# Blocks of x put into the rows of adj's loads, 44 loads in place of 81

**Profiler page.** The page is one execution under the profiler, slowest core; times in us unless marked ns, Lnnn a source line. Parts: engine busy times, 40 slices in busy tenths (PEclk is TensorE's granted clock), DMA queues, the critical chain, the costliest instruction groups (busy, mean ns, idle before and its releaser), DMA issues.

```text
span 134.4 us, 1355 instructions; the slowest of 8 cores (131.9 to 134.4 us)
## 1 busy us (share of the span) xinstructions
PE 106.6 (79%) x426; PEld 76.8 (57%) x426; DVE 95.4 (71%) x117; ACT 83.2 (62%) x102; POOL 0.7 (1%) x7
## 2 busy tenths in 40 slices
PE   0357785998789879897799997997788879899930
PEld 0124554676567657666567884665546556677920
DVE  0323385689959676877779886796777787799871
ACT  4431524857675754746588576657567488769951
POOL 2000000000000000000000000000000000000000
PEclk9999999599999999999999999999999999999996
DMA  4999999999999999999999999999999999992022
GB/s 102 221 241 316 360 307 327 339 357 335 307 339 318 350 296 355 307 337 333 333 325 320 348 328 310 362 324 330 316 305 282 321 343 326 307 272 109 5 80 78
DMA packets 12103, 38.88 MB, mean 289 GB/s; under 512 B 1344, under 2 KB 1600, under 8 KB 10304
## 3 DMA queue, kind: packets, MB, share of 16 engines
q1 hardware_dynamic: 12096, 38.80, 90.1%
HBM read 38.27 MB, written 0.52 MB: 289 GB/s over the span
## 4 chain that ended last, share of the span: by engine, by line
DMA 75%; PE 9%; DVE 4%; ACT 3%; SPq 3%; issue 2%; ACTq 0%; DVEq 0%
DMA raw<-adj 75%; PE acc L435 5%; ACT head L302 3%; PE tail L435 3%; SPq L218 3%; DVE rest L399 3%; PE rows L476 1%; DVE stats L339 1%; DVE last_t L407 0%; ACT normed L272 0%; ACT half_std L253 0%; ACTq L123 0%; DVE mean_var L343 0%; DVE rstd L370 0%; DVE inverse L354 0%
## 5 line engine op out<-in xcount | busy, mean ns | idle before, releaser
L399 DVE TENSOR_TENSOR rest<-raw,head 128x512 fp32r<-128x512 f32 (+3 forms) x65 | 77.3, 1207 | 30.3 <-ACT head L302 19.6
L302 ACT CAST head<-raw 128x512 fp32r<-128x512 f32 (+3 forms) x65 | 67.2, 1036 | 44.4 <-DMA raw<-adj 43.5
L435 PE MATMUL acc<-head,x_head 128*128 128x512 f32 x122 | 47.0, 446 | 22.3 <-ACT head L302 14.8
L435 PEld LDWEIGHTS acc<-head,x_head 128*128 128x128 f32 x122 | 22.1, 197 | 40.6 <-ACT head L302 31.1
L435 PE MATMUL acc<-head,x_rest 128*128 128x512 f32 x122 | 42.9, 413 | 0.0
L435 PE MATMUL acc<-rest,x_head 128*128 128x512 f32 x122 | 39.1, 407 | 0.0
L435 PEld LDWEIGHTS acc<-head,x_rest 128*128 128x128 f32 x122 | 24.5, 201 | 5.0
L435 PEld LDWEIGHTS acc<-rest,x_head 128*128 128x128 f32 x122 | 24.1, 197 | 5.6 <-DVE rest L399 0.2
L399 DVE TENSOR_TENSOR x_rest<-raw,x_head 128x512 fp32r<-128x512 f32 x16 | 11.0, 686 | 4.7 <-ACT x_head L302 4.7
L302 ACT CAST x_head<-raw 128x512 fp32r<-128x512 f32 x16 | 9.8, 614 | 2.0 <-DMA raw<-x 2.0
L435 PE MATMUL tail<-head,x_rest 128*128 128x256 f32 x12 | 2.7, 282 | 0.0
(11 more groups left out here) (29 smaller groups left out, 17.6 us busy)
## 6 DMA issues: line engine op xcount, KB each, us to landing
raw<-adj SPq DMA_DIRECT2D x14, 1024.0 KB, 21.1
raw<-adj SPq DMA_DIRECT2D x22, 512.0 KB, 17.7
raw<-adj SPq DMA_DIRECT2D x27, 256.0 KB, 12.7
raw<-x SPq DMA_DIRECT2D x16, 256.0 KB, 17.4
residual<-h SPq DMA_DIRECT2D x1, 512.0 KB, 11.2
out<-normed SPq DMA_DIRECT2D x2, 256.0 KB, 2.1
raw<-adj SPq DMA_DIRECT2D x2, 128.0 KB, 11.1
```

The lines of the kernel that those rows point to most:

```text
L302: nc.scalar.copy(head_of(load), raw_of(load)).then_inc(head_ready, 1)
L399: nc.vector.tensor_tensor(rest_of(load), raw_of(load), head_of(load).bitcast(fp32), ALU.subtract).then_inc(rest_ready, 1)
L435: last = nc.tensor.matmul(bank, x_part[:, (first + j) * F:(first + j + 1) * F], moving[:, j * width + cols.start:j * width + cols.stop], s ...
```

**Old kernel.**

| what | value |
|---|---|
| time, median of 3 runs | 136.22 us (136.09 to 137.08) |
| span of the profiled execution, slowest core | 134.4 us (all cores 131.9 to 134.4) |
| PE, DVE, ACT busy | 106.6, 95.4, 83.2 us |
| DMA | 12103 packets, 38.88 MB, mean 289 GB/s over the span |
| chain that ended last | DMA 75%, PE 9%, DVE 4%, ACT 3%, SP's queue 3% |

**Reference program.**

```python
x: (8192, 128) float32   adj: (8192, 8192) float32   h: (8192, 128) float32
ALPHA = 0.1
y = (1.0 - ALPHA) * (adj @ x) + ALPHA * h
out = _layernorm(x + y, axis=-1)    # (v - mean) / sqrt(var + 1e-5) over the 128 columns
```

**Patch.** Where a piece of adj holds rows of group 0, the block of x of the same k now stands ahead of it in the same rows, and one load brings both, so 44 loads bring adj and x in place of 81 (65 of adj and 16 of x). The pieces are cut anew: two blocks of k for both groups up to k = 46, then three, two and one for group 0, then four, two and one for group 1. The last three pieces stay as they are. Up to k = 46 the head and rest of x live in the rings beside those of adj, made by the same instruction; from there on, where group 1 needs them again, they are kept. The rings grow. h is loaded behind piece 12 in four loads of 4, 8, 12 and 104 partitions, into a tile of its own, and the own rows of x are copied out of `raw` by VectorE.

```diff
-RAW_COLUMNS, HEAD_COLUMNS, REST_COLUMNS = 16384, 6144, 6144
-PAIRED = [1] * 3 + [2] * 14 + [1] * 14
-FIRST = [2] * 5 + [1] * 8
-SECOND = [1] * 12
-TAIL = [1] * 4
+RAW_COLUMNS, HEAD_COLUMNS, REST_COLUMNS = 18432, 7168, 7168
+PAIRED = [1] * 4 + [2] * 21
+FIRST = [3] * 4 + [2] * 2 + [1] * 2
+SECOND = [4] * 2 + [2] * 2 + [1] * 4
+KEPT_FROM = sum(PAIRED)
+KEPT = KS - KEPT_FROM
 LAST_BLOCKS = 2
...
-PIECES, REACHED = pieces_of([((0,), [1], ALL_ROWS), ((1,), [1], ALL_ROWS), ((0, 1), PAIRED, ALL_ROWS), ((0,), FIRST, ALL_ROWS),
-                             ((1,), SECOND + TAIL, ALL_ROWS)])
+PIECES, REACHED = pieces_of([((0, 1), PAIRED, ALL_ROWS), ((0,), FIRST, ALL_ROWS), ((1,), SECOND, ALL_ROWS)])
 assert REACHED == [KS, KS - LAST_BLOCKS]
-BULK = len(PIECES) - len(TAIL)
+BULK = len(PIECES) - 4
 PIECES += [((1,), KS - LAST_BLOCKS, LAST_BLOCKS, (0, PART))]
 PIECES += [((1,), k, 1, (PART, C)) for k in range(KS - LAST_BLOCKS, KS)]
+H_AFTER = 12
+H_ROWS = [0, 4, 12, 24, P]
 END_OF_HALF = [len(PIECES) - LAST_BLOCKS - 1, len(PIECES) - 1]
 LAST_OF = [max(n for n in range(BULK) if g in PIECES[n][0]) for g in range(G)]
...
+def x_columns(piece):
+    gs, _, blocks, _ = piece
+    return blocks * F if 0 in gs else 0
 def columns(piece):
     gs, _, blocks, (row, row_end) = piece
-    return blocks * len(gs) * (row_end - row) * P
+    return x_columns(piece) + blocks * len(gs) * (row_end - row) * P
...
-LOADS = []
-for n, (gs, k, _, _) in enumerate(PIECES):
-    if 0 in gs and k % C == 0:
-        LOADS.append(("x", k // C))
-    LOADS.append(("adj", n))
-AT = {load: i for i, load in enumerate(LOADS)}
+def kept(piece):
+    gs, k, _, _ = piece
+    return 0 in gs and k >= KEPT_FROM
...
-PIECE_SIZES = [columns(piece) for piece in PIECES]
+LOAD_SIZES = [columns(piece) for piece in PIECES]
+RING_SIZES = [columns(piece) - (x_columns(piece) if kept(piece) else 0) for piece in PIECES]
 RAW_PLACE, RAW_NEEDS = around(LOAD_SIZES, RAW_COLUMNS)
-HEAD_PLACE, HEAD_NEEDS = around(PIECE_SIZES, HEAD_COLUMNS)
-REST_PLACE, REST_NEEDS = around(PIECE_SIZES, REST_COLUMNS)
+HEAD_PLACE, HEAD_NEEDS = around(RING_SIZES, HEAD_COLUMNS)
+REST_PLACE, REST_NEEDS = around(RING_SIZES, REST_COLUMNS)
...
-COPY_AFTER, TURN_AFTER, VAR_AFTER, HALF_STD_AFTER, NEWTON_AFTER, NEWTON_STEPS = 4, 5, 7, 10, 10, 4
+COPY_AFTER, TURN_AFTER, VAR_AFTER, HALF_STD_AFTER, NEWTON_AFTER, NEWTON_STEPS = 2, 3, 4, 5, 5, 4
 LOW_PARTS = [0, PART]
-RESIDUAL_AT = [5 + 3 * g for g in range(G)]
-SPLIT_AT = [at + 2 for at in RESIDUAL_AT]
+OWN_X_PIECES = [n for n, piece in enumerate(PIECES) if 0 in piece[0] and piece[1] < G * C]
+RESIDUAL_AT = [15 + 2 * g for g in range(G)]
+SPLIT_AT = [at + 1 for at in RESIDUAL_AT]
 LAY_AT = [at + 3 for at in SPLIT_AT]
...
         raw = sbuf("raw", [P, RAW_COLUMNS])
         head = sbuf("head", [P, HEAD_COLUMNS], fp32r)
         rest = sbuf("rest", [P, REST_COLUMNS], fp32r)
-        x_head = sbuf("x_head", [P, KS * F], fp32r)
-        x_rest = sbuf("x_rest", [P, KS * F], fp32r)
+        x_head = sbuf("x_head", [P, KEPT * F], fp32r)
+        x_rest = sbuf("x_rest", [P, KEPT * F], fp32r)
+        h_rows = sbuf("h_rows", [P, G, C * F])
         identity = sbuf("identity", [P, P])
         identity_r = sbuf("identity_r", [P, P], fp32r)
         residual = sbuf("residual", [P, G, C * F])
...
@@ -189,16 +196,27 @@
         block = ctx.enter_context(nc.Block())
-        def raw_of(load):
-            return raw[:, RAW_PLACE[AT[load]]]
-        def head_of(load):
-            what, i = load
-            return x_head[:, i * C * F:(i + 1) * C * F] if what == "x" else head[:, HEAD_PLACE[i]]
-        def rest_of(load):
-            what, i = load
-            return x_rest[:, i * C * F:(i + 1) * C * F] if what == "x" else rest[:, REST_PLACE[i]]
+        def raw_adj(i):
+            place = RAW_PLACE[i]
+            return raw[:, place.start + x_columns(PIECES[i]):place.stop]
+        def raw_x(i):
+            place = RAW_PLACE[i]
+            return raw[:, place.start:place.start + x_columns(PIECES[i])]
+        def kept_x(i):
+            first, blocks = PIECES[i][1] - KEPT_FROM, PIECES[i][2]
+            return slice(first * F, (first + blocks) * F)
+        def ring_adj(place, i):
+            return slice(place.start + (0 if kept(PIECES[i]) else x_columns(PIECES[i])), place.stop)
+        def weights(k, i, ring, place, stays):
+            if k >= KEPT_FROM:
+                return stays[:, (k - KEPT_FROM) * F:(k - KEPT_FROM + 1) * F]
+            at = place.start + (k - PIECES[i][1]) * F
+            return ring[:, at:at + F]
         def rows_of(g, c):
@@ -206,18 +224,16 @@
         @block.sync
         def _(sp):
-            for load in LOADS:
-                what, i = load
-                if RAW_NEEDS[AT[load]]:
-                    sp.wait_ge(rest_ready, RAW_NEEDS[AT[load]])
-                if what == "x":
-                    source = x[i]
-                else:
-                    source = adj[P * (ENDS[i] - columns(PIECES[i])):P * ENDS[i]].rearrange("(p w) -> p w", p=P)
-                sp.dma_start(raw_of(load), source).then_inc(landed[load], 16)
-                if load == ("adj", 3):
-                    sp.dma_start(residual[:, :, :], h).then_inc(h_landed, 16)
+            for i in range(len(PIECES)):
+                if RAW_NEEDS[i]:
+                    sp.wait_ge(rest_ready, RAW_NEEDS[i])
+                source = adj[P * (ENDS[i] - columns(PIECES[i])):P * ENDS[i]].rearrange("(p w) -> p w", p=P)
+                sp.dma_start(raw[:, RAW_PLACE[i]], source).then_inc(landed[i], 16)
+                if i == H_AFTER:
+                    for n, rows_at in enumerate(H_ROWS[:-1]):
+                        part = slice(rows_at, H_ROWS[n + 1])
+                        sp.dma_start(h_rows[part, :, :], h[part, :, :]).then_inc(h_landed[n], 16)
             for g in range(G):
...
@@ -275,7 +291,7 @@
             def split_residual(g):
-                act.wait_ge(residual_steps, 2 * (g + 1))
+                act.wait_ge(residual_steps, g + 1)
                 nc.scalar.copy(residual_head[:, g, :], residual[:, g, :]).then_inc(residual_head_ready, 1)
...
@@ -284,22 +300,23 @@
             act.wait_ge(identity_ready, 1)
             nc.scalar.copy(identity_r[:, :], identity[:, :]).then_inc(identity_r_ready, 1)
-            for load in LOADS:
-                what, i = load
-                if what == "adj":
-                    for g in range(G):
-                        if i == SPLIT_AT[g]:
-                            split_residual(g)
-                        if g < G - 1 and i == LAST_OF[g] + COPY_AFTER:
-                            copy_acc(g)
-                        if g < G - 1 and i == LAST_OF[g] + HALF_STD_AFTER:
-                            make_half_std(g)
-                act.wait_ge(landed[load], 16)
-                if what == "adj" and HEAD_NEEDS[i]:
+            for i in range(len(PIECES)):
+                for g in range(G):
+                    if i == SPLIT_AT[g]:
+                        split_residual(g)
+                    if g < G - 1 and i == LAST_OF[g] + COPY_AFTER:
+                        copy_acc(g)
+                    if g < G - 1 and i == LAST_OF[g] + HALF_STD_AFTER:
+                        make_half_std(g)
+                act.wait_ge(landed[i], 16)
+                if kept(PIECES[i]):
+                    nc.scalar.copy(x_head[:, kept_x(i)], raw_x(i))
+                if HEAD_NEEDS[i]:
                     act.wait_ge(piece_used, HEAD_NEEDS[i])
-                nc.scalar.copy(head_of(load), raw_of(load)).then_inc(head_ready, 1)
+                source = raw_adj(i) if kept(PIECES[i]) else raw[:, RAW_PLACE[i]]
+                nc.scalar.copy(head[:, HEAD_PLACE[i]], source).then_inc(head_ready, 1)
             copy_acc(G - 1)
             for g in range(G - 1):
                 center(g)
...
@@ -312,17 +329,14 @@
         @block.vector
         def _(dve):
             def make_residual(g):
-                own = slice(g * C * F, (g + 1) * C * F)
-                dve.wait_ge(h_landed, 16)
-                dve.wait_ge(rest_ready, AT["x", g] + 1)
-                nc.vector.scalar_tensor_tensor(out=residual[:, g, :], in0=residual[:, g, :], scalar=ALPHA,
-                                               in1=x_rest[:, own].bitcast(fp32), op0=ALU.mult,
+                if g == 0:
+                    for n in range(len(H_ROWS) - 1):
+                        dve.wait_ge(h_landed[n], 16)
+                dve.wait_ge(own_x_ready, len(OWN_X_PIECES))
+                nc.vector.scalar_tensor_tensor(out=residual[:, g, :], in0=h_rows[:, g, :], scalar=ALPHA,
+                                               in1=residual[:, g, :], op0=ALU.mult,
                                                op1=ALU.add).then_inc(residual_steps, 1)
-                dve.wait_ge(residual_steps, 2 * g + 1)
-                nc.vector.tensor_tensor(residual[:, g, :], residual[:, g, :], x_head[:, own].bitcast(fp32),
```

(114 more changed lines are left out.)

**Predicted.** The prediction took the loads to bound the kernel: 136.2 us, less 1.6 for longer rows, less 0.3, plus 0.3 for PE's waits at the end, so 134.6, leaning to 134.3 us for fewer load completions; range 132.0 to 136.4.

**Effect.** Run time went up by 5.2%.

The changed kernel took 143.1 us (142.29 to 143.96), the kernel before 136.45 us beside it: a ratio of 1.052, 95% interval 1.047 to 1.057. Slower by 5.2%, where faster by 1.4% was forecast. Every ratio here is worked out over single runs, with those in a slower state of the chip left out, and need not be the quotient of the two medians, here 1.049.

What follows compares the result with a forecast made beforehand.

Steps and rivals of the forecast that it cites:

- I count 0.3 us: Last group's start, two pieces of four blocks: PE waits longer for ACT and DVE; 0.3 us added to the time.
- the small pieces which follow take back most of the wait: Last group: small pieces behind the two of four blocks, order kept, recover most of PE's wait, leaving 0.3 us.
- The strongest way to the other side: All eight cores' reading sets the rate; coarse pieces near the end put PE 1.5 us further behind: 137.7 us; slower 0.11.
- its other half, that longer rows bring no rate: Loads, in the 137.7 us case: what all eight cores read together sets the rate, so longer rows bring nothing.
- the sum: Whole kernel: 136.2 - 1.6 - 0.3 + 0.3, so 134.6 us, leaning to 134.3.
- 1.6 us off the loads: Loads of adj and x: 10 MB take 31.9 us at 313.5 GB/s, 30.3 us at 330; 1.6 us off the path.
- the 313 and 314 GB/s of one core behind 100 us: Stretches with 2 KB rows alone, set against 326 and 332 GB/s with larger loads, to price the longer rows.
- the tenths counted for the start and for fewer completions: First 10 us with small loads: some tenths more; each load's own completion goes too, so leaning from 134.6 to 134.3 us.
- the loads for the bound until the last one has landed: Whole kernel: loads bound it, DMA engines 99% busy or more from 30 to 80 and 100 to 120 us.

**Why the prediction was wrong.**

**The main cause is the end.** The second group's sixteen blocks ahead of the last two came in pieces of 4, 4, 2, 2 and four of 1, and ScalarE's copy of the first group's sums was put two pieces behind that group's last one, between the two large pieces. ScalarE and TensorE then wait on each other: 2.0 us of TensorE for the first large piece, 2.7 us of ScalarE for the copy's operand, 2.5 us of TensorE for the second large piece, which stood behind the copy. From 110 to 120 us TensorE did 19 matmuls on the slowest core, where the slowest core before had done 44, eight of them short. This end put alone on the kernel before made it 6.8% slower; pieces of one block with the copy and its followers back at their old distances, in the changed kernel, took the loss from 5.2 to 1.1%.

**The step that failed is "I count 0.3 us" for the end.** The prediction looked at this very place, and said that the small pieces which follow take back most of the wait. They can't: TensorE's time at full clock was nearly all spoken for (9.55 us of 10 in that stretch before), so what it doesn't do while it waits is added behind the last load. With all else of the change in place the end measured 4.1 points, 5.6 us of about 136. It was read from sizes of pieces alone, not from the order within the queues: TensorE finishes the first group only behind the heads of the first large piece, and with no other piece in between the copy that waits for this stood directly ahead of the data that TensorE needed next. Cutting the large pieces to single blocks alone brought 3.2 points, setting the copy and its followers one piece later alone 1.9, the latter hardly clear of the noise. The strongest way to the other side was named rightly (coarse pieces near the end) but sized at 1.5 us, and its other half, that longer rows bring no rate, didn't come.

**The fallen clock made it worse, but isn't the cause.** While TensorE waited, its granted clock fell to 0.50 on the slowest core, and twelve matmuls took 5.49 us there and 3.03 us on a core at full clock. With added matmuls in the waits the clock stayed at 1.00 there and the ratio was still 1.043, against 1.052. In the changed kernel itself the three cores whose clock held were still 4.4 to 5.5 us longer than the same cores before. The Trainium skill says in "TensorE: Matmul & The Clock Gate" (Part 1: The HAM clock gate) that TensorE's clock is throttled by default and released by activity; the trace agrees, with 0.50 behind the waits and 1.00 with the waits filled.

**h was left out of the sum.** The change moved its load behind the twelfth piece counted from 0 and cut it into loads of 4, 8, 12 and 104 partitions. The prediction gave this no term. With the end put back and h as changed, the rate fell to 244 GB/s for 6 us where h's turn came and rose to 407 for the next 6, against 330 and 349 with h loaded early in one piece. Over the twelve us that is little less (325 against 340 GB/s), but TensorE did 29 matmuls in them and not 41, and its clock fell on all eight cores (a mean of 0.72 over 6 us). It didn't make up for that: at 102.7 us the slowest core still had 52 matmuls ahead of the first group's turn, where with h early it had 43 at 102.3 us. Put back alone, h took 1.7 points off the loss, and with the fine end 1.6. That makes the sum: 5.2 points are 4.1 for the end and 1.6 for h, less 0.5 for the rest of the change. The shares hold within the changed kernel; on the kernel before the end alone cost 6.8.

Whether being late or being cut does it was not tried apart. The packets suggest that the four loads don't use all sixteen DMA engines alike: the kernel before has 84 loads and stores and 1344 packets under 512 bytes, 16 for each; the changed kernel has 773, and with h in one load 752. The 44 loads and two stores at 16 each make 736, which leaves 37 for h in four loads, 4 + 8 + 12 + 13, and 16 in one. The Trainium skill's "DMA: Bandwidth & Descriptors" (Why a DMA increments its semaphore by 16 and not by 1) says that a load runs on the largest number of engines, up to 16, that divides the slowest dimension of both its sides; 37 agrees with that.

**The loads' own gain came, and brought less.** Fewer and longer rows were forecast to take 1.6 us off the loads. From 80 to 100 us the eight cores took 331 to 336 GB/s where they had taken 316 to 327, and the loads ended about 1 us earlier on the slowest core. The price had been read from the 313 and 314 GB/s of one core behind 100 us, and the 313 was the lowest of the eight (up to 330); the tenths counted for the start and for fewer completions were not measured apart. With all pieces cut as before and only x joined the rate was 323 to 328, so the larger pieces did most of it. With the end and h put back, what is left of the change made the kernel 0.5% faster (ratio 0.995, 0.991 to 0.999), some 0.7 us. In that kernel TensorE sets the end from 102 us on, so earlier loads alone can't bring more; the prediction took the loads for the bound until the last one has landed, though TensorE was 95% busy in the last 10 us of the stretch that it was to shorten. Cutting the front's pieces as before, with the fine end and the late h, left the time as it was (1.012 against 1.011).

**What to carry to other kernels.**

Where two engines are both close to full, merging loads near the end trades a little transfer time for a wait of the engine that works last: keep the last pieces small. Merging in the front raised the rate of the loads here, but brought no time while TensorE set the end. Whenever pieces are resized, read again every place that counts in pieces, above all an instruction that waits for a later engine and stands in an earlier engine's queue ahead of the data that this later engine needs. A side load can cost more than its bytes: give it a term, and undo it alone when the traces show a dip at its turn.

**What the runs showed that was not expected.**

A load of 0.5 MB in four uneven parts went with a fall of a full stream to 244 GB/s for 6 us, though the DMA engines showed as busy throughout (a share of 0.98), and 407 GB/s followed. TensorE, short of data, also fell to its lower clock for part of the next 12 us on seven of eight cores of the changed kernel (a mean of 0.72 over 6 us). Moving and cutting this load cost 1.6 to 1.7% in two pairs of runs.
